# Back keys and back row of the first batch, moved behind the second tile's scores

## What was changed

In batch 0 the three engines issue the back keys and the back row in step 1, behind the second tile's scores (on ScalarE behind its softmax), and not in step 0. The other three batches keep them in step 0. On ScalarE and VectorE the conversion of the last two pieces of context rows, and on VectorE the zeros, thereby stand ahead of them in batch 0.

```diff
@@ tensor_attention_0
                     if i == 0:
                         if b:
                             tensor_turn_out(q, b - 1)
+                            tensor_back_keys(q, b)
+                            tensor_back_row(q, b)
                         else:
                             tensor_fold_back(q)
+                    elif i == 1 and b == 0:
                         tensor_back_keys(q, b)
                         tensor_back_row(q, b)
@@ scalar_attention_0
                             scalar_fold_back(q)
+                        else:
+                            scalar_back_keys(q, b)
+                            scalar_back_row(q, b)
+                        convert(q, "a", context(0, b)[6:8])
+                    elif i == 1 and b == 0:
                         scalar_back_keys(q, b)
                         scalar_back_row(q, b)
-                        convert(q, "a", context(0, b)[6:8])
@@ vector_attention_0
-                        vector_back_keys(q, b)
-                        vector_back_row(q, b)
                         if b:
+                            vector_back_keys(q, b)
+                            vector_back_row(q, b)
                             vector_measure(q, "out", 0, b - 1)
                         convert(q, "d", context(0, b)[6:8])
                         if b == 0:
                             vector_zeros(q)
                     elif i == 1:
                         if b == 0:
+                            vector_back_keys(q, b)
+                            vector_back_row(q, b)
                             convert(q, "d", [("w", 0, 2)])
```

## The program it belongs to

```python
Q_char = _linear(char_emb, Wq_c, bq_c)
K_sub = _linear(subword_emb, Wk_s, bk_s)
V_sub = _linear(subword_emb, Wv_s, bv_s)
char2sub = softmax(Q_char @ K_sub.T * scale) @ V_sub
Q_sub = _linear(subword_emb, Wq_s, bq_s)
K_char = _linear(char_emb, Wk_c, bk_c)
V_char = _linear(char_emb, Wv_c, bv_c)
sub2char = softmax(Q_sub @ K_char.T * scale) @ V_char   # the way back
sub2char = _interp_linear(sub2char, 512)
gate = sigmoid(concat(char2sub, sub2char) @ Wg.T + bg)
x = x + tanh(g) * (gate * char2sub + (1 - gate) * sub2char)
```

## Baseline

| | |
|---|---|
| median of 3 runs | 1523.38 us (1519.08 to 1524.45) |
| profiled execution, its own time | 1525.2 us |
| its span | 1523.3 us |
| TensorE busy | 1376.2 us, 90% |
| VectorE busy | 789.0 us, 52% |
| ScalarE busy | 736.6 us, 48% |
| GpSimd busy | 500.8 us, 33% |

### One profiled run, no edit

The page is one execution under the profiler, slowest core; times in us unless marked ns, Lnnn a source line. Parts: engine busy times, 40 slices in busy tenths (PEclk is TensorE's granted clock), DMA queues, the critical chain, the costliest instruction groups (busy, mean ns, idle before and its releaser), DMA issues. The chain is left out here.

```text
span 1523.3 us, 25593 instructions
## 1 busy us (share of the span) xinstructions
PE 1376.2 (90%) x9908; PEld 1273.2 (84%) x9908; DVE 789.0 (52%) x1658; ACT 736.6 (48%) x1399; POOL 500.8 (33%) x389
## 2 busy tenths in 40 slices
PE   5799989989985999999999999999989859999997
PEld 5686866966854999999999998998979859999986
DVE  3645666666557353553454223465665775455321
ACT  3344544443443455555555454454443435666543
POOL 1200100100001664665665443122211115666543
PEclk8899999989997999999999999999998969999998
DMA  4302022021012453553553324022212145565322
GB/s 135 126 12 70 29 74 71 15 86 59 28 64 91 127 143 50 147 149 53 130 149 60 56 50 119 3 89 71 75 32 84 30 147 158 131 163 131 57 52 37
DMA packets 73677, 127.52 MB, mean 84 GB/s; under 512 B 7952, under 2 KB 53664, under 8 KB 73504
## 3 DMA queue, kind: packets, MB, share of 16 engines
q1 hardware_dynamic: 46816, 81.92, 16.4%
q0 software_dynamic: 26688, 43.34, 14.7%
HBM read 100.44 MB, written 24.79 MB: 82 GB/s over the span
## 5 line engine op out<-in xcount | busy, mean ns | idle before, releaser
L2409 DVE TENSOR_TENSOR m_hidden_lo<-m_act_out,m_hidden_hi 128x512 fp32r<-128x512 f32 x224 | 154.9, 692 | 365.5 <-ACT m_hidden_hi L2351 323.0
L420 PE MATMUL banks<-m_down_hi,m_hidden_hi 128*128 128x256 f32 x896 | 260.0, 290 | 4.2 <-DVE m_hidden_lo L2409 2.4
L420 PE MATMUL banks<-m_down_lo,m_hidden_hi 128*128 128x256 f32 x896 | 256.8, 287 | 2.2 <-issue 2.2
L420 PE MATMUL banks<-m_down_hi,m_hidden_lo 128*128 128x256 f32 x896 | 256.2, 286 | 0.0
L420 PE MATMUL banks<-m_xt_hi,m_up_hi 128*128 128x256 f32 x640 | 185.4, 290 | 5.1 <-DVE m_xt_lo L2392 2.8
L420 PE MATMUL banks<-m_xt_hi,m_up_lo 128*128 128x256 f32 x640 | 182.1, 284 | 0.0
L420 PE MATMUL banks<-m_xt_lo,m_up_hi 128*128 128x256 f32 x640 | 181.9, 284 | 0.0
L420 PEld LDWEIGHTS banks<-m_down_hi,m_hidden_hi 128*128 128x128 f32 x896 | 172.8, 193 | 9.1 <-issue 3.3
L420 PEld LDWEIGHTS banks<-m_down_lo,m_hidden_hi 128*128 128x128 f32 x896 | 173.0, 193 | 2.7 <-issue 2.6
L420 PEld LDWEIGHTS banks<-m_down_hi,m_hidden_lo 128*128 128x128 f32 x896 | 172.9, 193 | 0.0
L2488 POOL DMA_INDIRECT m_other_block<-rows,list_i x84 | 92.4, 1100 | 168.6 <-DVE list_i L1481 100.6
(11 more groups left out here) (365 smaller groups left out, 3551.9 us busy)
## 6 DMA issues: line engine op xcount, KB each, us to landing
stage<-in_down SPq DMA_DIRECT2D x22, 512.0 KB
stage<-in_ctx_cols SPq DMA_DIRECT2D x26, 402.0 KB
stage<-in_ctx_rows SPq DMA_DIRECT2D x20, 512.0 KB
stage<-in_up SPq DMA_DIRECT2D x20, 512.0 KB
m_stage<-in_up SPq DMA_DIRECT2D x11, 512.0 KB
m_stage<-in_down SPq DMA_DIRECT2D x10, 512.0 KB
rows<-xn SPq DMA_DIRECT2D x8, 528.0 KB, 3.9
stage<-in_ctx_picked SPq DMA_DIRECT2D x8, 512.0 KB
```

The source lines that it names most:

```text
L420: mm = q.e.matmul(dst, a, b, start=first and n == 0, stop=last and n == 2, skip_group_check=True)
L2409: q.e.tensor_tensor(lo, m.act[(n * HP + h) % ACTS], f32(hi), ALU.subtract).then_inc(*hidden_lo.mark((layer, n, h)))
```

## Timing with the edit

The edit hardly moved the run time (-0.32%).

The changed kernel took 1514.25 us (median of 20 runs, 1510.67 to 1520.55), beside 1519.34 us for the kernel before over 20 runs: a ratio of 0.9968, 95% interval 0.9953 to 0.9984. By this ratio that is 4.9 us less, between 2.4 and 7.1 us (the two medians differ by 5.1). The profiled execution took 1515.75 us, its span was 1513.9 us.

What follows compares the result with a forecast made beforehand. TensorE was taken to bound this stretch, held up twice in the first batch and slowed by its clock. The start of 1523.4 us less about 2 us gave 1521.4 us, range 1516.5 to 1525.2.

Steps and rivals of the forecast that it cites:

- the second hold: First batch, TensorE's wait for the tail of the second tile's probabilities: 2.84 us, ending at 71.23; to end 0.5 to 3 us sooner.
- TensorE's first hold: First batch, the 6.88 us before 45.94, waiting for the folded weights; about 0.8 us of it to be filled.
- the ring of three banks: Two banks still hold the folded products, so only 5 of 13 transposes fit ahead; the fourth take waits until 45.88.
- The slow clock behind this hold: After TensorE's first hold, granted clock 0.68 from 45.94 to 54.33 us; spent on scores, not back keys, nothing won.
- The way to a longer time: GpSimd's 2.35 us subtraction holds VectorE's folding by as much, the second hold gives nothing back: 1525.8 us.
- The zeros some 8 us sooner: VectorE writes the zeros ahead of the first probabilities, some 8 us sooner; the weight transfer is issued behind them.
- the back keys take about half back: Back keys' work on VectorE and ScalarE stands before the weight piece's conversion, taking about half of the zeros' gain.
- The sum: Whole program: 1523.4 less about 2 us gives 1521.4 us, the rest of the program staying as it was.
- The start, 1523.4 us: Time of the kernel before, from which the forecast subtracted about 2 us.
- no step of over 0.5%: Whole kernel: chance 0.90 of a time within 0.5%, 0.06 faster by over 0.5%, 0.04 slower.

## Review

### Why the prediction was right in its main mechanism and wrong in its size

The main cause of the measured 4.9 us is a memset. In batch 0, the first of four, VectorE writes zeros that SyncE's queue sends to memory ahead of the next weight transfers; before the change the queue waited 12.5 us for them, after it 3.8. The change, which was about the back keys, let VectorE write them 8.6 us sooner. So the weight piece that VectorE had waited for during 3.46 us was there when it was wanted; the tail of the second tile's probabilities came sooner, and TensorE's wait for it, the second hold, fell from 2.84 us to 0.24. The second tile's mix, TensorE's product of its probabilities with the context rows, began 4.38 us sooner, counted like all positions here from the start of the first softmax. With the zeros alone moved forward in the kernel before, and TensorE's order untouched, it began 4.81 us sooner than before and the ratio was 0.9967 (0.9942 to 0.9992). With the whole change and the zeros at their old time, it began 0.27 us later than before, and with the zeros 5.0 us later still, 6.24 us later, at a ratio of 1.0023 (1.0005 to 1.0041). At the last softmax of layer 0's attention the changed kernel and the one with the zeros alone moved stood within 0.3 us of each other, 3.3 to 3.6 us ahead of a second trace of the kernel before, which lies inside the measured 2.4 to 7.1; the changed kernel with the zeros at their old time was 0.2 ahead of it.

- *TensorE's first hold, 6.88 us of waiting for the folded weights, is filled by about 0.8 us only, since the ring of three banks keeps eight of thirteen transposes behind these weights.* Right: five ran ahead (0.78 us), eight waited for the same write.
- *The slow clock behind this hold is spent on the second tile's scores and nothing is won there.* In sum nearly right, in its parts not. The first tile's mix began 0.40 us sooner than before. The hold itself ended 1.95 us later. What made up for it was the transposes done ahead and the clock, which in the changed kernel came back to full about 3.1 us after TensorE took up work, beside about 5.3 before.
- *The way to a longer time: GpSimd's subtraction follows at once and holds VectorE's folding by its length, 2.35 us, and the second hold gives nothing back.* Its first half came true: a copy of 128x2 lasted 2.12 us beside it, and with the overlap taken away 0.17. Its second half did not, because the second hold had hung on the weight transfer. The overlap cost less than its length: without it the second tile's mix began 0.99 us sooner than in the changed kernel. The 1525.8 us that this way was given lay outside the prediction's own range, which ended at 1525.2.
- *The zeros some 8 us sooner; the back keys take about half back; the second hold ends 0.5 to 3 us sooner.* Right in mechanism: 8.6 us for the zeros, and the hold ended 3.06 us sooner (29.88 us behind the first softmax, 32.94 before), just past the upper end of the estimate. The sum took about 2 us, a value inside the estimate and 1.1 too small.
- *The step that failed: the sum ended with the second hold.* It left out what TensorE's clock did behind it. After the 2.84 us of idling the work up to the second tile's mix ran at a granted clock of 0.71 in 5.82 us, after 0.24 us at 1.00 in 4.50. That is 1.32 us, and with 3.06 it makes the 4.38 us by which the second mix began sooner. The prediction weighed the slow clock behind the first hold and not behind the second, though the same trace showed both.
- *The start, 1523.4 us, from three runs.* Twenty runs gave 1519.34. Of the 7.2 us between the forecast of 1521.4 and the measured 1514.25, this is the largest part, 4.0; the size of the hold is 1.1, the clock 1.3, and the other 0.7 are less than the interval of the comparison leaves open. As the forecast of a difference, 2 us off 1523.4 is a ratio of 0.9987, just outside the measured interval of 0.9953 to 0.9984. That no step of over 0.5% would be seen was right in this comparison and not in a second one.

Two things stay open. That second comparison of the same two kernels gave 0.9935 (0.9918 to 0.9952), 9.9 us, of which the trace again shows 4.28 in the first batch; what the other 5 are was not found. And the changed kernel with the zeros at their old time took, by its ratio of 0.9976 (0.9953 to 0.9999), 3.7 us less than the kernel before, though its second mix began no sooner. This interval overlaps with that of the kernel before compared with itself (0.9981 to 1.0017) as well as with that of the zeros alone (0.9942 to 0.9992), so its time does not show what the old place of the zeros costs; the positions in the traces do, with one execution of each kernel, or two.

### What to carry to other kernels

When work is moved, look at what moves up behind it, above all small writes that a transfer queue waits on: here 0.5 us of memset decided 4 us on the bounding engine, and moving that line alone was worth as much as the whole change. Price each hold of TensorE with the clock behind it, by the granted clock and the duration of the same work at either level. For a change of 0.3%, place the same instruction in both traces, counted from a common start, before the spans are compared: the two spans differed by 9.4 us, of which 4.4 lay in the batch that was changed.

### What the runs showed of the hardware

- TensorE's clock fell from 2.4 to 1.2 GHz for a while behind holds of these lengths: behind 2.72 and 2.84 us of idling in two traces of the kernel before, and 3.69 us in that of the changed kernel with the zeros at their old time, the granted clock over the next 5.8 us was 0.71. Behind 8.20 us, with the zeros later still, it was 0.57 over 6.96 us; behind 0.24 and 0.29 us in the changed kernel it stayed at 1.00. The return varied too: full clock came about 3.1 us after TensorE's first hold (6.84 us) in the changed kernel, and about 5.1 us after it when GpSimd's overlapping subtraction was taken away and the hold ended 2 us sooner, so that half of what the shorter hold had won was lost again.
- A copy of 128x2 elements on VectorE, 0.17 us by itself, lasted 2.12 us while GpSimd subtracted 128x1024 elements, to the end of that subtraction. A reduction out of PSUM just ahead of it took 0.15 us as always. Before the change, VectorE's subtraction of 128x256 elements just ahead of the zeros took 2.41 us beside a GpSimd subtraction, and after it 0.41 without one. The Trainium skill says in "SBUF — State Buffer", section "Who interferes with whom", that a VectorE copy in a mode of two ports and a GpSimd instruction exclude each other for the whole length of whichever issued first. The trace agrees, with 2.12 us beside 0.17, if this copy ran in such a mode, which no row shows.
- One stretch of the same program, from the third batch's last softmax to the fourth's first, took 70.50 us at a granted clock of 0.93 in one execution and 67.40 at 0.97 in another.
